# Kernel of two layers with gated attention and routed experts: the first stage of layer 0 reordered, its early loads and some weight queues changed

### What is the reference?

```python
# layer 0, attention (D = 256, H = 1024, S = 64); its input is layernorm(x)
emb = layernorm(x) + ctx_1024
q, k, v = emb @ wq + bq, emb @ wk + bk, emb @ wv + bv
w = pos_bias * (|i - j| < S)                    # a band of a 512 x 512 matrix, the same for all batches
ek = exp(k - max_t(k));  ew = exp(w - max_j(w))
y = sigmoid(q) * (ew @ (ek * v)) / (ew @ ek)
a = layernorm(y @ wo + bo + emb)
x = x + tanh(g_xattn[0]) * layernorm(relu(a @ w1 + b1) @ w2 + b2 + a)
# layer 0, feed forward: 8 experts (256 -> 256 -> 256), two for each token, and a shared one (256 -> 512 -> 256)
h = layernorm(x)
x = x + tanh(g_ffn[0]) * (relu(h @ ws1.T)**2 @ ws2.T + sum over the top 2 of weight_e * relu(h @ w1_e.T)**2 @ w2_e.T)
# layer 1: slot attention with a GRU (3 iterations), then 8 experts with silu(gate) * up and biases
```

### Which lines change?

In the first pass of stage A the order of stages differs (`FIRST_A`). VectorE embeds batch 0, makes the low parts of the three weights and then embeds batch 1; the rows made from gamma, beta and b2 come at the end of the list. TensorE turns the band behind the products of both batches. GpSimd's splits of w1, ws1 and the routers start when ek * v of the second batch is there. The band and the raw w1 and routers lie in buffers of their own, at addresses that the experts' weights use later. Both batches are loaded straight into X and S1, at the start, and X is not loaded again; the constant rows are loaded later. In the expert stages the first group of rows has a tile of its own (`first_rows`, which is S1), and the second group is loaded right behind it. In the first expert stage the raw weights of experts 2 to 7 and the five attention weights are loaded from ScalarE's queue.

```diff
+FIRST_A = {
+    "pool": ("turn0 turn1", "split0 turn0 turn1"),
+    "pe": ("turn0 turn1 qk0 qk1 v0 v1", "turn0 qk0 turn1 v0 qk1 v1 ewT0"),
+    "act": ("turn0 turn1 qk0 qk1 v0 v1", "turn0 tanh0 qk0 turn1 v0 ew0 qk1 v1"),
+    "dve": ("turn0 turn1 qk0 qk1 v0 v1", "turn0 first1 qk0 turn1 wmax0 v0 qk1 v1 ewT0 rows0"),
...
-        ONCE = {"act": ("tanh_g", "hbq", "w3_hi", "ew", "gt_hi", "wih_hi"),
-                "dve": ("w3_split", "bb", "g1", "be1", "row_max", "wmax", "ewT", "gt_lo", "wih_lo", "gbias"),
+        ONCE = {"act": ("w3_hi", "tanh_g", "hbq", "ew", "gt_hi", "wih_hi"),
+                "dve": ("w3_split", "row_max", "wmax", "ewT", "bb", "g1", "be1", "gt_lo", "wih_lo", "gbias"),
...
+        with ExitStack() as early:
+            sb("early_gap", [P, C * F1 + F1 // P * D], F32, early)
+            band = sb("band", [P, TT, T], F32, early)[:]
+            raw_w1 = sb("raw_w1", [P, C, H], F32, early)[:]
+            raw_r = [sb(f"raw_r{m}", [P, C, E], F32, early)[:] for m in two]
+        raw_ws1 = S2[0][:].rearrange("p j d -> p (j d)").rearrange("p (c o) -> p c o", c=C)
...
-                for item in ORDER_A[engine].split():
+                order = ORDER_A[engine]
+                if pair == 0 and engine in FIRST_A:
+                    order = order.replace(*FIRST_A[engine])
+                for item in order.split():
...
-        def attention_weights(sp):
-
-            for h in two:
-                sp.wait_ge(sem(f"x_out{h}"), 16 * PAIRS)
-            for dst, src in ((raw_wv, Wv), (raw_q, Wq), (raw_k, Wk), (raw_wih, wih), (raw_whh, whh)):
-                sp.dma_start(dst, src.rearrange("(c p) o -> p c o", p=P)).then_inc(sem("cw_raw"), 16)
+        def attention_weights(act, k):
+
+            if k == 0:
+                for h in two:
+                    act.wait_ge(sem(f"x_out{h}"), 16 * PAIRS)
+            dst, src = ((raw_wv, Wv), (raw_q, Wq), (raw_k, Wk), (raw_wih, wih), (raw_whh, whh))[k]
+            act.dma_start(dst, src.rearrange("(c p) o -> p c o", p=P)).then_inc(sem("cw_raw"), 16)
...
+        first_rows = S1[0][:, 0:G // P]
 
         def group_in(sp, m, t):
             r = sp.value_load(table[m][0:1, bass.ds(t + 2 * E, 1)], min_val=0, max_val=XROWS - G)
             if not isinstance(t, int):
                 counted(sp, m)
                 sp.wait_ge(sem(f"m{m}_turned"), t)
-            sp.dma_start(moe[m].xg[:], routed[m][bass.ds(r, G), :].rearrange("(a p) d -> p a d", p=P)).then_inc(sem(f"m{m}_xg"), 16)
+            into, name = (first_rows, "first_rows") if isinstance(t, int) and t == 0 else (moe[m].xg[:], f"m{m}_xg")
+            sp.dma_start(into, routed[m][bass.ds(r, G), :].rearrange("(a p) d -> p a d", p=P)).then_inc(sem(name), 16)
...
             group_in(sp, m, 0)
+            group_in(sp, m, 1)
             for e in range(3, E):
                 fill(sp, m, e, "filled")
 
-        def moe_sp(sp, m, more):
+        def moe_sp(sp, m):
             w = moe[m]
-            sp.wait_ge(sem(f"m{m}_turned"), 1)
-            group_in(sp, m, 1)
+            if m == 1:
+                raw_in(sp, 1, 1)
             for e in range(E):
                 if e == 1:
                     sp.wait_ge(sem("filled"), 16 * (4 + (m + 1) * (E - 3)))
-                if e == (2, 0)[m]:
-                    more(sp)
-                if 1 <= e < E - 1:
+                if m == 1 and 1 <= e < E - 1:
...
+                if m == 0 and 1 <= e < E - 1:
+                    raw_in(act, 0, e + 1)
+                if m == 0 and 2 <= e < 7:
+                    attention_weights(act, e - 2)
...
             def turn_rows(n):
 
-                pe.wait_ge(sem(f"m{m}_xg"), 16 * n)
+                rows_in = w.xg
+                if isinstance(n, int):
+                    pe.wait_ge(sem("first_rows"), 16 * (m + 1))
+                    rows_in = first_rows
+                else:
+                    pe.wait_ge(sem(f"m{m}_xg"), 16 * (n - 1))
                 for c in range(C):
                     for a in range(G // P):
-                        ins = pe.transpose(PS[:, 4, c * G + a * P:c * G + (a + 1) * P], w.xg[:, a, c * P:(c + 1) * P], ident[:])
+                        ins = pe.transpose(PS[:, 4, c * G + a * P:c * G + (a + 1) * P], rows_in[:, a, c * P:(c + 1) * P], ident[:])
                 ins.then_inc(sem(f"m{m}_turned"), 1)
...
-            sp.dma_start(rowv[:], rows.partition_broadcast(P)).then_inc(sem("const_in"), 16)
-            sp.dma_start(colv[:], cols).then_inc(sem("const_in"), 16)
+            def load_first(n):
+                sp.dma_start(X[n][:], x[n].rearrange("(j p) d -> p j d", p=P)).then_inc(sem(f"x_in{n}"), 16)
+                sp.dma_start(S1[n][:], ctx_in[n].rearrange("(j p) d -> p j d", p=P)).then_inc(sem(f"x_in{n}"), 16)
 
             def load_next(n):
-                if n:
+                if n > 2:
                     sp.wait_ge(sem("emb"), n)
                 sp.dma_start(NX[:], x[n].rearrange("(j p) d -> p j d", p=P)).then_inc(sem("next_in"), 16)
                 sp.dma_start(NC[:], ctx_in[n].rearrange("(j p) d -> p j d", p=P)).then_inc(sem("next_in"), 16)
 
             def load_residual(n, h):
-                if n >= 2:
-                    sp.wait_ge(sem(f"x_out{h}"), 16 * (n // 2))
+                sp.wait_ge(sem(f"x_out{h}"), 16 * (n // 2))
                 sp.dma_start(X[h][:], x[n].rearrange("(j p) d -> p j d", p=P)).then_inc(sem(f"x_in{h}"), 16)
 
-            load_next(0)
+            load_first(0)
             for k, src in enumerate((wq, wk, wv)):
                 sp.dma_start(HB[1][:, k].rearrange("p (c o) -> p c o", c=C), src.rearrange("(c p) o -> p c o", p=P)).then_inc(sem("w3_in"), 16)
-            load_next(1)
-            sp.dma_start(HB[0][:, 0:TT, :], pos_bias.rearrange("(i p) j -> p i j", p=P)).then_inc(sem("pb_in"), 16)
-            sp.dma_start(HB[1][:, 3:7, :].rearrange("p a b -> p (a b)").rearrange("p (c o) -> p c o", c=C), w1.rearrange("(c p) o -> p c o", p=P)).then_inc(sem("w1_in"), 16)
-            sp.dma_start(S2[0][:].rearrange("p j d -> p (j d)").rearrange("p (c o) -> p c o", c=C), ws1.rearrange("(c p) o -> p c o", p=P)).then_inc(sem("w1_in"), 16)
-            sp.dma_start(HB[1][:, 7, 0:C * E].rearrange("p (c o) -> p c o", c=C), router1.rearrange("(c p) o -> p c o", p=P)).then_inc(sem("w1_in"), 16)
-            sp.dma_start(HB[1][:, 7, C * E:2 * C * E].rearrange("p (c o) -> p c o", c=C), router2.rearrange("(c p) o -> p c o", p=P)).then_inc(sem("w1_in"), 16)
+            load_first(1)
+            sp.dma_start(colv[:], cols).then_inc(sem("const_in"), 16)
+            sp.dma_start(band, pos_bias.rearrange("(i p) j -> p i j", p=P)).then_inc(sem("pb_in"), 16)
+            sp.dma_start(rowv[:], rows.partition_broadcast(P)).then_inc(sem("const_in"), 16)
+            sp.dma_start(raw_w1, w1.rearrange("(c p) o -> p c o", p=P)).then_inc(sem("w1_in"), 16)
+            sp.dma_start(raw_ws1, ws1.rearrange("(c p) o -> p c o", p=P)).then_inc(sem("w1_in"), 16)
+            sp.dma_start(raw_r[0], router1.rearrange("(c p) o -> p c o", p=P)).then_inc(sem("w1_in"), 16)
+            sp.dma_start(raw_r[1], router2.rearrange("(c p) o -> p c o", p=P)).then_inc(sem("w1_in"), 16)
...
-            for n in two:
-                load_residual(n, n)
...
-            for h in two:
-                power(h)
+            power(0)
...
-            pool.wait_ge(sem("w1_in"), 64)
-            raw_w1 = HB[1][:, 3:7, :].rearrange("p a b -> p (a b)").rearrange("p (c o) -> p c o", c=C)
-            raw_ws1 = S2[0][:].rearrange("p j d -> p (j d)").rearrange("p (c o) -> p c o", c=C)
-            raw_r = [HB[1][:, 7, m * C * E:(m + 1) * C * E].rearrange("p (c o) -> p c o", c=C) for m in two]
-            split = [(raw_r[0], rw[0][:], rw[1][:]), (raw_r[1], rw[2][:], rw[3][:]),
-                     (raw_w1, W1[:, 0], W1[:, 1]), (raw_ws1, WS1[:, 0], WS1[:, 1])]
-            for raw, hi, lo in split:
-                pool.tensor_copy(hi, raw).then_inc(sem("pool_c"), 1)
-            for k, (raw, hi, lo) in enumerate(split):
-                pool.wait_ge(sem("pool_c"), 13 + k + 1)
-                pool.tensor_tensor(lo, raw, hi.bitcast(F32), ALU.subtract).then_inc(sem("w1_split"), 1)
-
+            power(1)
             for stage, n, h in stages_a("pool"):
                 if stage == "in":
                     power(h)
                 elif stage == "turn":
 
                     pool.wait_ge(sem("inT_ps"), n + 1)
+                    if n == 0:
+                        pool.wait_ge(sem("const_in"), 32)
                     pool.tensor_tensor(EMB[h][:], EMB[h][:], tiles(row("bo")), ALU.add).then_inc(sem("embo"), 1)
+                elif stage == "split":
+                    pool.wait_ge(sem("ekv"), 2)
+                    pool.wait_ge(sem("w1_in"), 64)
+                    split = [(raw_r[0], rw[0][:], rw[1][:]), (raw_r[1], rw[2][:], rw[3][:]),
+                             (raw_w1, W1[:, 0], W1[:, 1]), (raw_ws1, WS1[:, 0], WS1[:, 1])]
+                    for raw, hi, lo in split:
```

(104 more changed lines are left out.)

### What does the profiler show before the change?

One profiled execution on the slowest core, in us unless ns is written; L12 is line 12 of the kernel. 1 busy time (PEld: TensorE's weight loads), 2 busy tenths in 40 slices (PEclk: granted clock), 3 DMA queues, 4 the chain that ended last, 5 costly groups with the idle time before them and its releaser, 6 DMA issues.

```text
span 1367.1 us, 17137 instructions
## 1 busy us (share of the span) xinstructions
PE 1127.2 (82%) x5906; PEld 890.0 (65%) x5906; DVE 750.6 (55%) x1778; ACT 385.2 (28%) x705; POOL 359.7 (26%) x290
## 2 busy tenths in 40 slices
PE   2898989989866676899999968999999389999940
PEld 1646867567555664676877636868786179998930
DVE  5565754675734445555656554454546646666642
ACT  1204032041222323234242332332422033333310
POOL 4302244040411225321010132010101622224235
PEclk8899999999978988999999999999999789999975
DMA  7700014000256653100000010000000855535435
GB/s 263 261 1 31 0 53 148 0 1 1 80 167 202 168 157 119 35 28 0 1 0 0 16 51 27 0 1 0 0 1 3 264 167 184 181 103 183 147 104 173
DMA packets 91890, 113.66 MB, mean 83 GB/s; under 512 B 6576, under 2 KB 77488, under 8 KB 91696
## 3 DMA queue, kind: packets, MB, share of 16 engines
q1 hardware_dynamic: 72480, 78.46, 17.6%
q0 software_dynamic: 19344, 34.35, 8.7%
HBM read 76.09 MB, written 36.70 MB: 83 GB/s over the span
## 4 chain that ended last, share of the span: by engine, by line
PE 54%; DVE 18%; POOL 8%; issue 7%; DMA 5%; ACT 5%; SPq 3%; DVEq 0%; POOLq 0%; ACTq 0%
PE PS L198 12%; PE PS L200 11%; PE PS L199 11%; PE PS L1659 6%; PE PS L1549 4%; POOL routed L777 4%; PE PS L1520 4%; DMA xg<-routed 3%; POOL HB L837 2%; DVE S L1072 2%; POOL rstd L770 2%; DVE st L1053 1%; DVE SM L1343 1%; PE PS L1425 1%; PE PS L1577 1%
## 5 line engine op out<-in xcount | busy, mean ns | idle before, releaser
L770 POOL TENSOR_TENSOR rstd<-ve,minus_half 128x4 f32<-128x4 f32 x40 | 40.6, 1014 | 398.9 <-DVE ve L1060 248.8
L198 PE MATMUL PS<-xt,split 128*128 128x256 f32 x412 | 122.4, 297 | 13.3 <-issue 10.2
L1431 PE MATMUL PS<-ones_bf 128*128 128x512 bf16 x424 | 111.5, 410 | 16.3 <-DMA routed<-S,dest 16.3
L199 PE MATMUL PS<-xt,split 128*128 128x256 f32 x412 | 120.3, 292 | 0.0
L200 PE MATMUL PS<-xt,split 128*128 128x256 f32 x412 | 120.0, 291 | 0.0
L456 POOL TENSOR_TENSOR split<-raw,split 128x1024 fp32r<-128x1024 f32 (+1 forms) x15 | 66.6, 4442 | 139.4 <-DMA raw<-down_w 84.2
L198 PEld LDWEIGHTS PS<-xt,split 128*128 128x128 f32 x412 | 83.2, 202 | 16.7 <-issue 12.9
L1659 PE MATMUL PS<-VP,HB 128*128 128x257 f32 x384 | 85.8, 382 | 4.4 <-DVE VP L1356 4.4
L198 PE MATMUL PS<-split,hs 128*128 128x256 f32 x244 | 79.4, 325 | 11.1 <-DVE hs L516 9.6
L1431 PEld LDWEIGHTS PS<-ones_bf 128*128 128x128 bf16 x424 | 42.3, 105 | 70.9 <-issue 38.4
L777 POOL DMA_INDIRECT routed<-S,dest x64 | 66.4, 1038 | 68.1 <-DVE dest L1139 50.3
(11 more groups left out here) (301 smaller groups left out, 2748.9 us busy)
## 6 DMA issues: line engine op xcount, KB each, us to landing
xg<-routed SPq DMA_DIRECT2D x44, 256.0 KB, 2.8
outputs<-y SPq DMA_DIRECT2D x40, 256.0 KB, 3.6
outputs<-zeros SPq DMA_DIRECT2D x3, 2048.0 KB, 16.1
routed<-zeros SPq DMA_DIRECT2D x20, 256.0 KB, 3.0
raw<-m_w SPq DMA_DIRECT2D x16, 256.0 KB, 5.9
split<-m_w POOLq DMA_DIRECT2D x16, 256.0 KB, 5.0
x_base<-X SPq DMA_DIRECT2D x8, 512.0 KB, 3.8
raw<-gate_w SPq DMA_DIRECT2D x8, 512.0 KB, 8.2
```

The source lines that it names most:

```text
L198: pe.matmul(out_, a[1], b[0], start=first, stop=False)
L199: pe.matmul(out_, a[0], b[1], start=False, stop=False)
L770: pool.tensor_tensor(rstd[h][:], ve[h][:], minus_half[:], ALU.pow).then_inc(sem("rstd_ready"), 1)
L1431: pe.matmul(free.rearrange("p (a b) -> p a b", b=P), ones_bf[:], ones_bf[:].unsqueeze(1).to_broadcast([P, TT, P]), start=True, stop=True)
```

### How long did it take before?

| | |
|---|---|
| time, median of 3 runs | 1370.53 us (1364.76 to 1375.53) |
| profiled execution | 1368.85 us, span 1367.1 us |
| PE busy | 1127.2 us (82%) |
| DVE busy | 750.6 us (55%) |
| ACT busy | 385.2 us (28%) |
| POOL busy | 359.7 us (26%) |
| mean granted TensorE clock | 0.936 of full speed |

### Did it help?

Change in run time: -2.8%.

The changed kernel takes 1332.34 us (median of 4 runs, 1331.76 to 1333.26), the kernel before 1370.26 us (median of 4). The ratio is 0.9724, with a 95% interval of 0.9685 to 0.9763: 38 us less. The profiled execution took 1333.26 us, its span 1331.5 us.

The account below looks back on a forecast made before the run. The prediction took VectorE's order, not TensorE, to limit the first pass, and waits for rows to cost the first expert stage. Sum: 1370.5 - 17 - 12 - 2 = 1339.5 us; predicted 1340, range 1327 to 1357.

Parts of the forecast that it names:

- 17 us in the first attention stage: First attention stage: den0, at 64.95 us before, was put at 48, a gain of 17 us that the stage's end shares.
- 12 in the first expert stage: First expert stage: of TensorE's 28.0 us in 8 waits for a group's rows, 12 us were to go.
- 2 in the second: Second expert stage: a gain of 2 us.
- First product and den0: First pass: first product near 18 us, some 22 us earlier; part given back, den0 at 48, a gain of 17 us.
- what den0 gains the end of the stage gains: First attention stage: from den0 on a chain of TensorE and VectorE work, so its 17 us gain reaches the end.
- VectorE's order is the limit: First pass: not TensorE but VectorE's order limits; low parts came at 30.60 us behind batch 1, first product at 39.60.
- a check that they end in time: First attention stage: GpSimd's splits end near 59 us, ahead of the layer norm needing them near 75, so cost little.
- the two paths named: First expert stage: seven weight loads before a 7.43 us load, and two 1.3 us issues at six experts, leave SyncE's queue.
- the first path: First expert stage: the rows' load of 7.43 us stood behind seven weight loads issued just before it on SyncE's queue.
- The way to a slower kernel: ScalarE's loads delay relu 10 us, raw weights collide with rows, 24 us more; first stage's gain 8: 1396 us; slower 0.03.

### Why was the prediction right, and which terms were off?

The forecast was 1340 us, 1327 to 1357; the kernel takes 1332.3 us. It was added up from 17 us in the first attention stage, 12 in the first expert stage and 2 in the second. The profiled executions have 19.7, 19.3 and -3.4.

**The main cause** of the 38 us lies in two places of about equal size. The first attention stage ends 19.7 us earlier, because batch 1's work on VectorE and GpSimd's long splits no longer stand in the way of the first products. With the old order of VectorE (and of GpSimd's small step for batch 1) and GpSimd's early splits put back together, the stage ended at 374.6 us instead of 357.8, which is 16.8 of the 19.7 us, and the kernel took 1344.9 us, 12.5 of the 38. And the first expert stage is shorter, 110.8 instead of 130.1 us, because the experts' raw weights are now loaded from ScalarE's queue and earlier, and no longer from SyncE's queue between a store and a later group's rows. With all weight loads put back there the stage took 128.9 us and the kernel 1349.0 us, 16.6 of the 38 us; with only the attention weights put back it took 1330.7, so the raw weights are what counts. Whether it is the queue or the earlier moment was not separated. In three other profiled runs with this stage as changed it took 113.3 to 113.8 us, so its gain is 16.3 to 19.3 us. What is left, 2.9 us of the first stage and 1.2 of the expert stage in these profiles (9 us by the medians), was not taken apart.

**First product and den0: right mechanism, too small.** The prediction had the low parts of the three weights behind batch 0 at once, the first product near 18 us, and then 5 of the 22 us given back before den0 (the first product with the turned band). The product started at 16.8, and den0 came 21.8 us earlier, so only 1.0 of 22.8 us was given back. From the first product to den0 it was 25.4 us before and 26.4 after, where the forecast had 30. The new waits are there, as said: the copy of the turned band is waited for, 2.99 us. But other steps became shorter. The 24 products of batch 0 ran from 16.8 to 22.6 us at full granted clock (0.23 us apart), 5.8 us, where before they took 8.1, the first half of them 0.43 us apart. The low parts took 1.75 instead of 2.59 us. And batch 1's scalings and its addition take 1.38 and 1.23 us; before they ran beside GpSimd's instructions and took 4.64 and 2.79. The prediction took the 2.59 us over from that disturbed stretch and did not reckon with the other steps getting shorter. It also said that what den0 gains the end of the stage gains, and 2.1 of the 21.8 us were lost: 1.7 of them in den0's own 48 matmuls, 22.45 us instead of 20.77, which began at a granted clock of 0.50 behind the 2.99 us wait. That is not so in each execution: in one other profiled run with this wait the clock stayed at full and they took 20.84 us.

**"VectorE's order is the limit": half of it.** With only the old order put back den0 came 9.8 us later and the kernel took 1342.8 us; with only GpSimd's splits put beside batch 1's work, 7.0 us later and 1339.8 us. The prediction gave the splits no part in the start, only a check that they end in time. That check was right: they ended at 51.5 us and the first layer norm behind them began at 73.3. But their worth lies in where they were taken from.

The Trainium skill, page "SBUF — State Buffer", section "SBUF: two separate sides", says that VectorE and GpSimd contend for one pair of ports, which one instruction holds to its end; a VectorE instruction in a two-port mode, or one with two SBUF inputs against a GpSimd instruction that reads SBUF, must wait when GpSimd has started first. The traces agree: beside a split, the 128x2 addition with two SBUF inputs took 4.43 us instead of 0.16, while the reduction out of PSUM just before it, beside another split, took its usual 1.21 us.

**First expert stage: 12 us predicted, 19.3 measured, and by one of the two paths named.** The prediction named the load of 7.43 us behind seven weight loads, and the two issues at each of six experts. With only the five attention weights back in SyncE's queue the kernel took 1330.7 us, no more than the 1332.3 of the changed one: the first path is worth nothing on balance, since beside the same loads on ScalarE's queue an expert's weights and two groups' rows come late instead. What counts is the two raw loads at each of six experts. They stood between the store of a group and the rows of a later one. These rows were issued 4.0 to 4.5 us after the store and took 3.3 to 4.6 us to land (behind the attention weights 6.8 and 7.4); in the changed kernel 2.8 to 3.7 us and, but for two that follow a 768 KB load, 2.7 to 3.1. From ScalarE's queue the raw loads are issued 1.5 to 5.6 us earlier, counted from the store, as the rows of the last group are taken over, and run beside rows that have more time to spare (5.7 us to land at worst, with a wait of 1.7 us behind them). Nor did the wait for the second group simply go, as the prediction had it: without its early load TensorE waited 4.8 us for the second group, with it 3.1 us for the third, and at that point the stage is 1.7 us ahead. (Without it the kernel took 1337.4 us, but the stage's 113.9 us are no more than three runs with the early load had.)

**The clock was left out of the sum.** Before the change the waits of 4.9 and 8.9 us were followed by 5 us at a granted clock of 0.50, the lower of its two levels. The mean granted clock of the stage rose from 0.84 to 0.95, and the same matmuls took 6.1 us less busy time. Waits of 13.1 us became a gain of 19.3. In the three other profiled runs with this stage as changed, the clock was 0.91 to 0.94 and the matmuls took 4.0 to 5.6 us less.

**The second expert stage gained nothing.** The prediction gave it 2 us. TensorE did not wait there for the second group's rows before the change, so their early load had nothing to win. The stage took 229.9 us after and 226.5 before in the profiled runs, but 226.0 to 228.9 us in five other runs with the changed code there. So the code's own spread covers the 3.4 us, and nothing shows that the change costs them. In the profile after, one weight load landed 13.1 us after its issue instead of 11.1, and TensorE stood still behind it.

**The way to a slower kernel did not happen.** It had ScalarE's issues delay its relu, and the early raw loads collide with the rows. ScalarE issues the two raw loads in about 1 us, while TensorE still works on the last group. The collisions came, but mostly met rows with slack, except behind the two 768 KB loads, where rows took 5.9 and 5.0 us and TensorE waited 3.1 us for the first of them.

### What carries over to other kernels?

Look whether a load that an engine waits for follows others in the same queue: 12 loads of 256 KB, moved to another engine's queue and to an earlier moment, were worth 18 us here (1349.0 against 1330.7 us, with the attention weights in SyncE's queue in both). Count what the wait does to the clock of the matmuls behind it as well. Before a difference of a stage in two profiles is called the worth of an edit, look at the same stage in runs that leave it alone: here it spread over 3 us. Before durations are taken from a trace for a new order, look at what ran on GpSimd beside them; a VectorE chain of short steps can be held by each long GpSimd instruction, so long GpSimd work belongs beside long TensorE stretches.

### What did the runs show of the hardware that was not expected?

- A VectorE addition over 2 elements took 4.43 us beside a GpSimd instruction of 4.55 us, 28 times its 0.16 us. Its length was set by GpSimd's instruction, not by its own size.
- With 13.1 us of waits gone, the 542 matmuls of the first expert stage were busy for 6.1 us less at a mean granted clock of 0.95 instead of 0.84. A single wait of 2.99 us in the first stage was followed by a granted clock of 0.50 and 1.7 us more for the 48 matmuls behind it (22.45 us); in the run without the early second group, with the same wait ahead of them, the clock stayed at full and they took 20.84 us.
- Whether the queue or the earlier moment of the raw loads is what frees the rows was not separated: every run changed both at once. In the Trainium skill, page "DMA: Bandwidth & Descriptors", section "Queues, rings and completion order", SyncE and ScalarE have a queue of rings each on the same 16 DMA engines, which take turns between the queues packet by packet. By that a second queue gives turns, not bandwidth. The trace fits it: groups' rows that were issued together with raw weights from ScalarE's queue took 3.3 to 5.7 us to land instead of 2.8.
